# Gated slot attention block on one core: low-rank product by chunk, quartered first weights, weight splits at other places, no empty output step

## What was changed

Five things change together.

1. Low-rank part: `low_rank(slot)` makes u of one chunk from `hs_raw` and the raw Ws1, four fp32 matmuls of 128 columns: chunk 0 before the loop, the others in steps 1 to 15 behind the transposes of `o_gated`. ACT (`u_hi`) and DVE (`u_lo`) put it into `u_all`, which stays in SBUF for all groups. Batch loads, `u_scratch` and `load_u` are gone; the row of ones that was in the buffer by a memset comes as a bias column (`one_row`). Every reused buffer gets its own tile.
2. Start: WQ, WK, WV and WG of group 0 come as quarters of 128x512, each with its own semaphore, split by quarters (`first_hi`, `first_lo`) and multiplied by quarters (`first_project`). The chunk is loaded first, Ws2 apart from the other tables; a tiny ACT copy comes first of all on ACT, and the first matmul is WQ's.
3. The output step of zeros is gone: in step i the transposes, Wo product and store of step i - 1 are made from i = 2.
4. Group change: the WV split goes from step c = 2 to the head of step c = 3 (DVE in two halves), WK's subtraction from DVE to POOL, the WG load behind it; on ACT the splits of WQ and WG stand ahead of the copy of qT instead of behind prob's exp. In all steps the copy of qT now stands ahead of prob's exp on ACT.
5. Last batch: `scale_ffn` and `split_ffn` stand behind eps_sum on DVE instead of at the end of the step, and ACT's copy of wf_hi ahead of qT's.

The core of the diff:

```diff
@@ sync @@
+            load_hs(0, 0)
+            for k in range(KT):
+                load_first(WQ, k)
             sp.dma_start(ws1_raw[:, :], ws1).then_inc(ws1_in, 16)
-            load_batch(0)
...
+            sp.dma_start(small[:, 0:TABLE_COLS], small_in[:, 0:TABLE_COLS]).then_inc(const_in, 16)
+            for k in range(KT):
+                load_first(WK, k)
+            for k in range(KT):
+                sp.wait_ge(first_lo_made, KT * WQ + k + 1)
+                load_first(WV, k)
+            sp.dma_start(small[:, TABLE_COLS:], small_in[:, TABLE_COLS:]).then_inc(ws2_in, 16)
             load_hs(1, 1)
...
                 if left >= 2:
                     sp.wait_ge(hs_hi_made, done(u, c))
                     sp.wait_ge(hs_lo_made, done(u, c))
+                    if done(u, c) <= CHUNKS:
+                        sp.wait_ge(u_mm, done(u, c))
                     load_hs(c % 2, chunk)
-                    sp.wait_ge(s_mm, done(u, c))
-                    load_u(c % 2, chunk)
+                if c == 3 and last:
+                    sp.wait_ge(wk_lo_made, g + 1)
+                    load_w(WG, g + 1)
...
                 if c == 2 and last:
-                    w_split(g * 4 + 5)
+                    w_split(g * 4 + 1, g * 3 + 1)
                     load_w(WV, g + 1)
-                    w_split(g * 4 + 6)
-                    load_w(WG, g + 1)
@@ gpsimd, step @@
+                    if last and c == 2:
+                        pool.wait_ge(w_hi_made, g * 4 + 2)
+                        pool.tensor_tensor(w_lo[WK][:, :], w_raw[SLOT[WK]][:, :], w_hi[WK][:, :].bitcast(F32),
+                                           ALU.subtract).then_inc(wk_lo_made, 1)
@@ scalar @@
+            def u_hi(n):
+                act.wait_ge(u_mm, n)
+                act.activation(u_all[:, P * (n - 1):P * n], u_acc, ACT.Identity, bias=one_row
+                               ).then_inc(u_hi_made, 1)
...
+            act.wait_ge(halves_set, 1)
+            copy(sum_sq[:, :], minus_half[:, :])
             hs_split(0, 16)
+            first_hi(WQ)
...
+            u_hi(1)
+            first_hi(WK)
+            first_hi(WV)
+            act.wait_ge(ws2_in, 16)
+            ws2_hi(0, H)
             hs_split(1, 16)
             from_bank(qT[:, :], bank_t[:, :], qT_mm, 1, qT_made)
+            first_hi(WG)
             exp_s(0, 1)
@@ vector @@
+            def u_lo(n):
+                dve.wait_ge(u_hi_made, n)
+                cols = slice(P * (n - 1), P * n)
                 for q in (32, 96):
-                    last = minus_hi(part[b % 2][q:q + RANK, :].bitcast(F32R), u_bank[q:q + RANK, :],
-                                    oT_hi[q:q + RANK, :])
+                    last = minus_hi(u_all[q:q + 32, cols], u_acc[q:q + 32, :], u_all[q:q + 32, cols])
                 last.then_inc(u_made, 1)
...
+            first_lo(WQ)
+            u_lo(1)
+            first_lo(WK)
             dve.wait_ge(const_in, 16)
             rotate_q(0, 1, first=True)
+            first_lo(WV)
+            ws2_lo(0, H, 2)
             rotate_k(0, 1)
             clip(1)
+            first_lo(WG)
@@ tensor @@
+            def low_rank(slot):
                 for k in range(KT):
+                    mm = pe.matmul(u_acc, ws1_raw[:, P * k:P * k + P], hs_raw[slot][:, P * k:P * k + P],
                                    start=k == 0, stop=k == KT - 1)
                 mm.then_inc(u_mm, 1)
...
+            first_project(WQ, bank_qv).then_inc(q_mm, 1)
+            pe.wait_ge(ws1_in, 16)
+            low_rank(0)
+            first_project(WK, bank_kg).then_inc(k_mm, 1)
...
-                pe.wait_ge(o_norm_made, i)
-                transposes(o_gated).then_inc(oT_mm, 1)
+                if i > 1:
+                    pe.wait_ge(o_norm_made, i - 1)
+                    transposes(o_gated).then_inc(oT_mm, 1)
+                if n <= CHUNKS:
+                    low_rank(nxt)
...
                 pe.wait_ge(ok_scaled, i)
+                if n <= CHUNKS:
+                    pe.wait_ge(u_made, n)
```

More of the change, by code:

```diff
@@ L96, in gated_slot_attention_block @@
         hs_lo = [sb(f"hs_lo{s}", KT * P, F32R) for s in range(2)]
-        u_part = [sb(f"u_part{s}", P, F32R) for s in range(2)]
         rope_a, rope_b, q_rot = sb("rope_a", F), sb("rope_b", F), sb("q_rot", F)
@@ L393, in _ @@
         def _(pool):
-            for t in part:
-                pool.memset(t[:, :], 1.0).then_inc(ones_set, 1)
-            for t in (wo_hi, wo_lo):
-                pool.memset(t[:, :].bitcast(F32), 0.0).then_inc(zeroed, 1)
-            pool.memset(o_gated[:, :], 0.0).then_inc(o_gated_made, 1)
-            pool.memset(var[:, :], 1.0).then_inc(var_made, 1)
-            pool.memset(minus_half[:, :], -0.5).then_inc(zeroed, 1)
+            pool.memset(minus_half[:, :], -0.5).then_inc(halves_set, 1)
             def hs_split(slot, n):
@@ L578, in step @@
                 i, n = done(u, c), done(u, c, 1)
+                if last and c == 3:
+                    w_split(WV, next_raw_in(WV, g))
                 if left >= 2:
@@ L582, in step @@
                     tick(0, 0)
[L583 to L586 removed]
+                if i > 1:
+                    from_bank(oT_hi, bank_t[:, :], oT_mm, i - 1, oT_hi_made)
+                if n <= CHUNKS:
+                    u_hi(n)
                 if last and c == 2:
@@ L591, in step @@
                     w_split(WG, next_raw_in(WG, g))
+                if left == CB - 2:
+                    act.wait_ge(wf_scaled_made, KT)
+                    copy(wf_hi[:, :], w_raw[1][:, :]).then_inc(wf_hi_made, 1)
                 if left:
                     from_bank(qT[:, :], bank_t[:, :], qT_mm, n, qT_made)
+                act.wait_ge(ok_shifted, i)
+                act.activation(prob, prob, ACT.Exp).then_inc(prob_made, 1)
+                if left:
                     exp_s((c + 1) % 2, n)
@@ L604, in step @@
                     turned((c + 1) % 2, n, c == CB - 1)
-                    if last and c == 2:
-                        w_split(WV, next_raw_in(WV, g))
                     act.wait_ge(g_mm, n)
@@ L776, in step @@
                 i, n = done(u, c), done(u, c, 1)
+                if last and c == 3:
+                    w_split_half(WV, g * 4 + 3, 0)
                 if left:
@@ L783, in step @@
                 dve.scalar_tensor_tensor(okT, okT_acc, SCALE, enzT[:, :], ALU.mult, ALU.mult).then_inc(ok_scaled, 1)
-                lo(oT_lo[:, :], bank_t[:, :], oT_hi[:, :], oT_hi_made, i, oT_lo_made)
+                if i > 1:
+                    lo(oT_lo, bank_t[:, :], oT_hi, oT_hi_made, i - 1, oT_lo_made)
+                if n <= CHUNKS:
+                    u_lo(n)
+                if last and c == 3:
+                    w_split_half(WV, g * 4 + 3, 1)
                 dve.wait_ge(ok_mm, i)
@@ L815, in step @@
                     tick(3, 3)
-                if last and c == 2:
-                    w_split(WK, g * 4 + 6)
                 if left:
@@ L1005, in step @@
                 if left:
-                    pe.wait_ge(u_in[nxt], (u * 2 + ((c + 1) // 2 + 1)) * 16)
-                    pe.matmul(slots_acc, u_part[nxt][:, :], ws2_cols(g, last and c == CB - 1), start=True,
+                    if last and c == CB - 1:
+                        pe.wait_ge(ws2_made, 6)
+                    u_cols = slice(P * (i % CHUNKS), P * (i % CHUNKS) + P)
+                    pe.matmul(slots_acc, u_all[:, u_cols], ws2_cols(g, last and c == CB - 1), start=True,
                               stop=True).then_inc(s_mm, 1)
@@ L1023, in step @@
                     pe.wait_ge(wo_lo_made, u + 1)
-                for h in range(HG):
-                    mm = product(bank_a[:, :], cols((oT_hi, oT_lo), P * h, P), cols((wo_hi, wo_lo), D * h, D),
-                                 start=h == 0, stop=h == HG - 1)
-                mm.then_inc(out_mm, 1)
+                if i > 1:
+                    for h in range(HG):
+                        mm = product(bank_a[:, :], cols((oT_hi, oT_lo), P * h, P), cols((wo_hi, wo_lo), D * h, D),
+                                     start=h == 0, stop=h == HG - 1)
+                    mm.then_inc(out_mm, 1)
                 pe.wait_ge(pT_made, i)
```

308 lines of the change are left out of this document (133 added, 175 removed).

## The computation

```
q, k, v, g = x@Wq.T, x@Wk.T, x@Wv.T, x@Wg.T        # q and k get RoPE
s  = clip(x @ Ws1.T @ Ws2.T + bs2, -32, 32)         # Ws1 is 16x512: rank 16
z  = cumlogsumexp(s, time);  es = exp(s);  enz = exp(-z)
A  = where(causal, q@k.T / sqrt(128), 0)
ok = enz * (A @ es);   qv = softmax(ok)
W2 = where(causal, (qv*enz) @ es.T, 0);   o = W2 @ v
o  = o * rsqrt(mean(o*o)+1e-5) * g_norm * g*sigmoid(g)
x  = layernorm(x + o @ Wo.T)
x  = layernorm(x + x @ (weight*scale).T + bias)
```

## Where the time went without the edit

| | |
|---|---|
| median of 3 runs | 1505.05 us (1504.58 to 1508.19) |
| the profiled execution | 1506.76 us |
| its span, first to last instruction | 1504.1 us |
| PE busy | 1461.3 us (97%) |
| DVE, ACT, POOL busy | 906.9, 518.7, 503.1 us |
| granted TensorE clock, mean | 0.996 |

### One profiled run, no edit

The page is one execution under the profiler, slowest core; times in us unless marked ns, Lnnn a source line. Parts: engine busy times, 40 slices in busy tenths (PEclk is TensorE's granted clock), DMA queues, the critical chain, the costliest instruction groups (busy, mean ns, idle before and its releaser), DMA issues.

```text
span 1504.1 us, 22717 instructions
## 1 busy us (share of the span) xinstructions
PE 1461.3 (97%) x9072; PEld 1187.4 (79%) x9072; DVE 906.9 (60%) x1616; ACT 518.7 (34%) x995; POOL 503.1 (33%) x445
## 2 busy tenths in 40 slices
PE   7999999999999999999999999999999999999988
PEld 3788888887788888887788888888788888887766
DVE  4555656566665656555765655556665565656667
ACT  5333323234332323333332333223433322323346
POOL 2423323332332333224233322423332242333245
PEclk9999999999999999999999999999999999999999
DMA  8311112022211202112420211112221111212123
GB/s 296 108 48 39 59 46 74 28 98 95 74 59 46 74 24 74 47 39 80 137 74 24 74 46 39 58 47 95 87 102 46 40 59 46 74 37 68 64 86 124
DMA packets 51413, 106.55 MB, mean 71 GB/s; under 512 B 5360, under 2 KB 15600, under 8 KB 46960
## 3 DMA queue, kind: packets, MB, share of 16 engines
q1 hardware_dynamic: 49008, 100.95, 20.0%
q10 hardware_dynamic: 2304, 4.20, 0.7%
HBM read 82.84 MB, written 22.28 MB: 70 GB/s over the span
## 4 chain that ended last, share of the span: by engine, by line
PE 82%; POOL 5%; DVE 5%; ACT 4%; issue 2%; DMA 2%; POOLq 0%; DVEq 0%; SPq 0%; ACTq 0%
PE bank_kg L863 23%; PE bank_qv L863 19%; PE bank_a L863 11%; PE bank_t L877 7%; POOL o_gated L446 4%; PE bank_wo L1061 4%; PE bank_a L898 3%; PE bank_e L890 3%; PE bank_wo L1036 3%; PE bank_wo L977 2%; PE bank_c L1066 2%; DMA w_raw<-w_groups 1%; ACT w_hi L477 1%; POOL rms L444 1%; PE bank_wo L1040 1%
## 5 line engine op out<-in xcount | busy, mean ns | idle before, releaser
L444 POOL TENSOR_TENSOR rms<-var,minus_half 128x4 f32<-128x4 f32 x64 | 65.3, 1020 | 620.9 <-DVE var L829 620.9
L863 PE MATMUL bank_qv<-w_hi,hs_hi 128*128 128x512 f32 x512 | 208.6, 407 | 2.7 <-DVE w_lo L632 2.7
L863 PE MATMUL bank_kg<-w_hi,hs_hi 128*128 128x512 f32 x512 | 207.7, 406 | 1.0 <-DVE rope_b L652 1.0
L863 PE MATMUL bank_qv<-w_hi,hs_lo 128*128 128x512 f32 x512 | 203.3, 397 | 0.0
L863 PE MATMUL bank_qv<-w_lo,hs_hi 128*128 128x512 f32 x512 | 202.6, 396 | 0.0
L863 PE MATMUL bank_kg<-w_hi,hs_lo 128*128 128x512 f32 x512 | 202.6, 396 | 0.0
L863 PE MATMUL bank_kg<-w_lo,hs_hi 128*128 128x512 f32 x512 | 201.8, 394 | 0.0
L414 POOL TENSOR_TENSOR k_rot<-rope_a,rope_b 128x512 f32<-128x512 f32 x64 | 82.4, 1288 | 207.7 <-DVE rope_b L652 207.7
L686 DVE RECIPROCAL enzT<-cumsT 128x256 f32<-128x256 f32 x64 | 112.2, 1753 | 63.5 <-ACT cumsT L521 49.6
L477 ACT ACTIVATE oT_hi<-bank_t 128x512 fp32r<-128x512 f32 x65 | 39.0, 599 | 264.1 <-PE bank_t L877 264.1
L410 POOL TENSOR_TENSOR q_rot<-rope_a,rope_b 128x512 f32<-128x512 f32 x64 | 82.5, 1289 | 111.0 <-DVE rope_b L652 111.0
(11 more groups left out here) (173 smaller groups left out, 3072.0 us busy)
## 6 DMA issues: line engine op xcount, KB each, us to landing
w_raw<-w_groups SPq DMA_DIRECT2D x32, 1024.0 KB, 5.0
x_scratch<-part SPq DMA_DIRECT2D x65, 256.0 KB, 2.0
hs_raw<-hs_cols SPq DMA_DIRECT2D x64, 256.0 KB, 2.9
part<-x_scratch SPq DMA_DIRECT2D x49, 256.0 KB, 2.8
batch_raw<-hs_cols SPq DMA_DIRECT2D x4, 1024.0 KB, 8.1
u_part<-u_scratch SPq DMA_DIRECT2D x64, 64.0 KB, 2.6
part<-hs_rows SPq DMA_DIRECT2D x16, 256.0 KB, 3.0
w_raw<-x_scratch SPq DMA_DIRECT2D x16, 256.0 KB, 2.7
```

Source lines behind the costliest of these rows:

```text
L444: pool.tensor_tensor(rms[:, :], var[:, :], minus_half[:, :], ALU.pow).then_inc(rms_made, 1)
L863: mm = pe.matmul(dst, x, y, start=start and n == 0, stop=stop and n == 2, **kw)
```

## On the chip

Faster: a run takes 1.1% less time than it did.

The changed kernel takes **1488.76 us** (median of four, 1486.89 to 1491.95), the kernel before 1506.19 in the same comparison: a ratio of 0.9886, 95% interval 0.9862 to 0.991. The forecast was 1487.3 us, with a range of 1480 to 1496. The profiled execution took 1487.25 us with a span of 1485.4, against 1506.76 and 1504.1, so 18.7 us of span are to be placed.

What follows compares the result with a forecast made beforehand. TensorE, busy for 97% of the span, was taken to bound the kernel. Terms of -13.9, +13.4, -2.6, -12.0 and -2.7 sum to -17.8 us, from the median of 1505.05 to 1487.3 us, range 1480 to 1496 (own range 1481 to 1493).

Steps and rivals of the forecast that it cites:

- Term 1: Start up to the first loop step: batch products leave, weights come in quarters; loop starts at 32, -13.9 us.
- Term 2: Fifteen steps get the chunk's low-rank product on TensorE, 0.89 us each: +13.4 us, bounds 12.8 and 15.
- Term 3: Step 1 loses the empty output's transposes and Wo product, 3.34 us, but 0.73 of pT is uncovered: -2.6 us.
- Term 4: Three group changes: TensorE's waits for the copies of qT and kT and for o_gated go, -12.0 us.
- its two halves on VectorE take 1.14 each: Group change: WV's split halves, one before q's rotation, one before ok_max, each 1.14 us, no due time missed.
- the forecast's three parts: Group-change waits over three changes: qT's copy 6.3 us, kT's copy 3.8, GpSimd's slow o_gated 2.2.
- The row against WK's place: Group change: VectorE's eps_sum took 0.66 us beside GpSimd's es_lo, so GpSimd's 5.2 us WK subtraction might block VectorE.
- Term 5: Last batch: FFN scale and split moved behind eps_sum remove TensorE waits of 1.49 and 1.00 us: -2.7 us.
- The start stayed short: Rival: the start stays long, with a cold clock throughout the loop starts at 38; 1493.3 us, chance 0.10.
- GpSimd did not win the port: Rival: GpSimd's WK subtraction gets the port first, 2.8 us at each of three group changes; 1495.7 us, chance 0.08.
- WG's load held nobody: Rival: at group changes WG's load holds qT's copy and WV's copy holds oT, 4 us each; 1499.3, chance 0.05.
- u was never waited for: Rival: okT's transposes wait for u in the first 15 steps; at 2 us a step 1517 us, chance 0.03.

Runs made afterwards that it cites:

- e2_wv_c2: Changed kernel with the WV split back in step c = 2, WK's subtraction back on VectorE, WG's load right behind WV's: 1496.15 us.

## Afterwards

### Why the prediction was right, point by point

- **Term 1, the start: right in sum, the clock's part wrong.** Forecast 32 for the loop start, measured 31.58. The waits behind WQ and WK: 1.81 for 1.6, 1.94 for 2.2. From WV's start to WG's it is 6.19 us, for 2.8 + 0.7 + 2.8 = 6.3. But six of the first matmuls were slow and not twelve, and the fall in WG that was priced at 1.5 to 2 us did not come in the profiled run. It came in WV, where it cost nothing, since TensorE would have waited for WG's first quarter anyway. In five of the seven other profiles of kernels with this same start the fall is in WG, and there it costs: 6.08 to 6.66 us from WG to the first scores, against 5.05 to 5.14. The eight have their first scores at 30.67 to 33.71, 32.1 in the mean. So the profiled run was the luckiest, and the fair value of the term is nearer -12.8 (before has one profile only).
- **The total has luck in it.** The forecast was -17.8. With -12.8 for the start and nothing for the tail the stretches of the table sum to -15.6 us. The medians differ by 17.4 in this comparison and by 15.4 in the later one (1504.84 and 1489.42). The forecast of 1487.3 started from 1505.05 for the kernel before, which had 1506.19 in the comparison; that is 1.1 of the 1.5 us by which the median lies above the forecast.
- **Term 2, the product: right.** 0.89 per step in steps 2 to 14, and 0.89 again when doubled. Part of it is not the product's: 0.08 is in the transposes before it.
- **Term 3, the empty output: right.** Step 1 shortened by 2.5 net of the product, 2.6 forecast; 0.76 of uncovered pT against 0.73, and the covering projection got it back.
- **Term 4, the group changes: 11.2 for 12.0; the failing step is "its two halves on VectorE take 1.14 each".** For the second half that took 2.28. I set it by its due time and didn't ask what GpSimd does then: q's rotation and, right behind it, hs_lo of the next chunk. That is 0.29 of wait and 0.08 behind it, at each change, 1.1 in all, and the 3 to 1 split took exactly that away. The old waits themselves went in full: -11.2 less 1.1 is -12.3, and the forecast's three parts, 6.3, 3.8 and 2.2, sum to 12.3 (it says 12.2). Put back one at a time, the ACT order costs 5.3 at the changes (some 6.4, less the 1.1 of the late WV, which those waits hide) and the WV split 5.4 without the fall of the clock.
- **The row against WK's place did not bite.** VectorE was first by 1.6 us, and the reciprocal was not slowed. The same rule bit at WV instead, where I had not looked. VectorE's split (two SBUF inputs) beginning at 716.47 lasts 1.60; o_gated ended 0.53 later, and 0.53 + 1.14 = 1.67. The one beginning at 720.77 lasts 2.28; hs_lo ended 1.21 later, and 1.21 + 1.14 = 2.35. The Trainium skill (SBUF — State Buffer, section "SBUF: two separate sides") says that the loser of the shared pair blocks fully until the other's instruction ends, and that of VectorE's operations only those with two SBUF inputs or in a two-port mode take part: by that rule the trace agrees within 0.1 us, the 1.75 us reciprocal included.
- **Term 5: right**, 2.8 for 2.7, and the old place brings both waits back.
- **The rivals.** The start stayed short; GpSimd did not win the port; WG's load held nobody; u was never waited for, with 2.0 us to spare in step 2. The kernel is faster by 17.4 us, well over the 4.5 that can be told from no change.
- **Not foreseen:** 1.6 us of the 18.7 are from the tail, where TensorE's clock fell in the profiled run of before and not in that of after. In the trace of before:

```profile
1431.00:1434.00 3.00, 1.90 (x6) 0.62 0.01 3
```

  That is no effect of the change: other runs of kernels with the changed tail show 79.0 to 80.3.

### What to carry to other kernels

Price a move by what it costs at its new place and gives at its old: here 13.4 us against some 8, by estimate, so that the move only came out even together with another edit, and the gain lay elsewhere. Price a slow stretch of TensorE by the wait that follows it: a fall of the clock ahead of a wait for VectorE cost nothing here. When a VectorE instruction with two SBUF inputs is put at a due time, look at GpSimd's rows in the same microseconds; split it so that the long part lies beside the short one. Compare single profiles by intervals between marks, not by their spans: here the intervals repeat to hundredths and the spans don't to 3 us.

### What the runs showed of the hardware

- **Most of the spread of this kernel's time comes from TensorE's granted clock in two sparse places.** Where nothing was changed, the start varied from 30.67 to 33.71 us and the tail from 77.61 to 80.28 over eight and eleven profiles, while all steps between agreed within 0.04 us (step 45 apart). The four executions of the changed kernel go by the clock as well: 1486.89 and 1487.25 us at a mean of 0.998, 1490.26 at 0.996, 1491.95 at 0.994. WV in the start ran at 0.50 in the profile above; in the kernel with the WV split moved back, whose start is the same code, the window of the same stretch is

```profile
19.00:24.00 5.00, 3.80 (x17) 1.00 0.07 27
```

  Before the fall in the profile above the engine had stood idle twice, for 1.81 and 1.94 us, with a projection between; in the last loop step, before the falls of the other kernels, for 0.8, 1.1 and 1.5 us with work between. It fell with a single wait too: in e2_wv_c2 the clock went down at the first group change in a single wait of 1.88 us, and not at the other two, in waits of 1.21 and 1.14. But the same waits stand in profiles without a fall, as in the last loop step of the changed kernel, so they don't decide alone. The Trainium skill (TensorE: Matmul & The Clock Gate, Part 1) says that the same kernel shows different numbers of slow matmuls at its beginning from run to run, since the gate's phase is free-running. These runs agree: of WQ's twelve matmuls 6 to 12 are slow in the eight profiles with the same start. That the falls behind short waits are drawn in the same way is argued, not shown.
- **Matmuls that nobody reads, put into such waits, bought 2.3 us** (0.16%), at no cost in the last step: the tail is 77.62, as in the profiles without a fall and without fillers.
- **At the program's beginning the records say 1.00 while the first matmuls take 0.63 us**, the length that they have at 0.50 elsewhere. The matmul's own duration is the surer sign there.
